# Row turns moved one product ahead of the products that read them, and the message head's later turns put behind its first outputs

## The edit

At the graph layers' products (`t3`, `t4`), the second group of rows is turned after three products instead of four, the third after six instead of eight. At the gate (`t5`) and the router (`t7`) each later group is turned one product earlier. For the q products the first turn moves behind all the down products of the last expert, and the later ones stand one product ahead. In the message head both later turns (`th`) come right after the first four outputs. ScalarE and VectorE get their copies, norms and splits in the matching order. Three further moves are in the diff: the normed rows are stored from ScalarE's queue instead of the sync engine's, where they stood behind the loads of the expert bank, and those loads are started earlier; VectorE makes the low part of the transposed gates before the routing positions instead of after; and GpSimd waits for the stored outputs after the fifth fetch of rows, not before it.

```diff
+EARLIER = (range(0, 3), range(3, 6), range(6, NT))
+def one_ahead(turn, rows):
+    return [x for g in range(3) for x in turned(turn)[g] + [(rows, t) for t in EARLIER[g]]]
...
-       + woven(turned("t3"), turned("wp1")) + all_of("wr1", NT) + ...
+       + one_ahead("t3", "wp1") + all_of("wr1", NT) + ...
-       + woven(turned("t4"), turned("wp2")) + ...
+       + one_ahead("t4", "wp2") + ...
-       + [("wl2", t) for t in range(8)] + turned("t5")[0] + [("wl2", t) for t in range(8, NT)] + [("gl", 0)]
-       + turned("t5")[1] + [("gl", 1)] + turned("t5")[2] + [("gl", 2)] + ...
+       + [("wl2", t) for t in range(8)] + turned("t5")[0] + [("wl2", t) for t in range(8, NT)]
+       + turned("t5")[1] + [("gl", 0)] + turned("t5")[2] + [("gl", 1), ("gl", 2)] + ...
-       + turned("t6")[0] + [(LAST_D, t) for t in GROUPS[2]] + by_group("q", 4)[0]
-       + turned("t6")[1] + by_group("q", 4)[1] + turned("t6")[2] + by_group("q", 4)[2] + ...
+       + [(LAST_D, t) for t in GROUPS[2]] + turned("t6")[0] + [("q", i) for i in range(3)] + turned("t6")[1]
+       + [("q", i) for i in range(3, 6)] + turned("t6")[2] + [("q", i) for i in range(6, 12)] + ...
-       + by_tile("w1")[2] + by_tile("hd")[0] + [("th", 1)] + by_tile("hd")[1] + [("th", 2)] + by_tile("hd")[2]
-       + woven(turned("t7"), by_group("lg", 1)) + [("lgt", 0)]
+       + by_tile("w1")[2] + by_tile("hd")[0] + [("th", 1), ("th", 2)] + by_tile("hd")[1]
+       + turned("t7")[0] + by_tile("hd")[2] + turned("t7")[1] + [("lg", 0)] + turned("t7")[2] + [("lg", 1), ("lg", 2)]
+       + [("lgt", 0)]
...
@@ ScalarE, graph layers (the gate's and the router's copies likewise move one product ahead) @@
                 root(l + 2, 2)
-                h_high(l + 1, range(0, 3))
                 to_cols(f"t{l + 3}", GROUPS[1])
-                h_high(l + 1, range(3, 7))
+                h_high(l + 1, range(0, 6))
                 to_cols(f"t{l + 3}", GROUPS[2])
-                h_high(l + 1, range(7, 10))
+                h_high(l + 1, range(6, 10))
...
@@ ScalarE, message head @@
             root(6, 2)
+            head_rows(0)
             head_relu(2)
-            head_rows(0, 1, 2, 3)
             head_cols(1)
-            head_rows(4, 5)
+            head_cols(2)
+            head_rows(1, 2, 3, 4, 5)
             root(7, 0)
             head_rows(6, 7)
             norm_rows(7, 0)
-            head_cols(2)
+            store_rows(0)
             head_rows(8, 9)
...
@@ VectorE, graph layers @@
                 low_cols(l + 2, f"t{l + 3}", GROUPS[0])
+                for t in range(4, 8):
+                    norm2(t)
                 relu_stats(9)
                 spreads(2)
-                for t in range(4, 7):
+                row_ready(dve, f"bp{l + 1}")
+                h_row(l + 1, 0)
+                scales(l + 2, 2)
+                for t in range(8, NT):
                     norm2(t)
-                scales(l + 2, 2)
-                for t in range(7, NT):
-                    norm2(t)
...
@@ VectorE, last expert's down products @@
                     scales(5, 0)
-                    down(GROUPS[1])
+                    down(range(4, 6))
+                    low_cols(5, "t6", GROUPS[0])
+                    down(range(6, 8))
                     spreads(1)
-                    low_cols(5, "t6", GROUPS[0])
-                    down(GROUPS[2])
+                    down(range(8, 9))
                     scales(5, 1)
+                    down(range(9, 10))
...
@@ VectorE, message head: the later low parts after outputs 0 and 1, not 3 and 7 @@
-                if t in (3, 7):
-                    head_low(1 + t // 4)
+                if t < 2:
+                    head_low(1 + t)
...
@@ VectorE, routing @@
+            split_hidden(2)
+            for i, (c0, w) in enumerate(CH):
+                ...
             dve.wait_ge(rows_stored, 48)
             own(dve.tensor_scalar(tile_i, sloti[0:TP, :], 7, None, ALU.logical_shift_right))
...
-            split_hidden(2)
-            for i, (c0, w) in enumerate(CH):
-                ...
...
@@ sync engine's queue @@
+            sp.wait_ge(mx_full, MJ[("mb", 5)] + 1)
+            load_bank(0, 0)
+            load_bank(0, 2)
+            sp.wait_ge(mx_full, MJ[("th", 2)] + 1)
+            load_bank(0, 4)
             sp.wait_ge(w_used, len(UNITS) - 1)
-            for e in range(0, E, 2):
-                load_bank(0, e)
-            for g in range(3):
-                ...
-                rows_normed(sp, 7, t1)
-                sp.dma_start(d_xg..., R1t[:, t0:t1, :]).then_inc(rows_stored, 16)
+            load_bank(0, 6)
...
@@ GpSimd @@
-            pool.wait_ge(out_stored, 16 * NT)
             for q in range(2 * NS):
                 ...
                 if q + 4 < 2 * NS:
                     fetch_rows(q + 4)
+                if q == 0:
+                    pool.wait_ge(out_stored, 16 * NT)
```

More of the change, by code:

```diff
@@ L118 @@
        + all_of("wr0", NT) + all_of("cnt", 3) + all_of("wp0", NT) + all_of("h0", 1) + all_of("ag0", 12) + all_of("wl0", NT)
-       + woven(turned("t3"), turned("wp1")) + all_of("wr1", NT) + all_of("h1", 1) + all_of("ag1", 12) + all_of("wl1", NT)
-       + woven(turned("t4"), turned("wp2")) + all_of("wr2", NT) + all_of("h2", 1) + all_of("ag2", 12)
-       + [("wl2", t) for t in range(8)] + turned("t5")[0] + [("wl2", t) for t in range(8, NT)] + [("gl", 0)]
-       + turned("t5")[1] + [("gl", 1)] + turned("t5")[2] + [("gl", 2)] + all_of("glt", 1) + all_of("b2", 1)
+       + one_ahead("t3", "wp1") + all_of("wr1", NT) + all_of("h1", 1) + all_of("ag1", 12) + all_of("wl1", NT)
+       + one_ahead("t4", "wp2") + all_of("wr2", NT) + all_of("h2", 1) + all_of("ag2", 12)
+       + [("wl2", t) for t in range(8)] + turned("t5")[0] + [("wl2", t) for t in range(8, NT)]
+       + turned("t5")[1] + [("gl", 0)] + turned("t5")[2] + [("gl", 1), ("gl", 2)] + all_of("glt", 1) + all_of("b2", 1)
        + all_of("u0", 4) + all_of("wb", 6) + [("u0", 4), ("u0", 5)] + all_of("d0", NT)
@@ L125 @@
        + all_of(LAST_U, 4) + [(LAST_D, t) for t in GROUPS[0]] + [(LAST_U, 4), (LAST_U, 5)] + [(LAST_D, t) for t in GROUPS[1]]
-       + turned("t6")[0] + [(LAST_D, t) for t in GROUPS[2]] + by_group("q", 4)[0]
-       + turned("t6")[1] + by_group("q", 4)[1] + turned("t6")[2] + by_group("q", 4)[2] + [("head", i) for i in range(2)] + [("k", i) for i in range(12)]
+       + [(LAST_D, t) for t in GROUPS[2]] + turned("t6")[0] + [("q", i) for i in range(3)] + turned("t6")[1]
+       + [("q", i) for i in range(3, 6)] + turned("t6")[2] + [("q", i) for i in range(6, 12)] + [("head", i) for i in range(2)] + [("k", i) for i in range(12)]
        + [("v", t) for t in range(3)] + [("shift", 0)] + [("dot", i) for i in range(3)]
@@ L732, in stream_pe @@
                     turn_group(f"t{l + 2}", l + 1, g, lambda t: R1t[:, t, :])
-                    for t in GROUPS[g]:
+                    for t in EARLIER[g]:
                         mx_evacuated(pe, (f"t{l + 2}", t))
@@ L740, in stream_pe @@
             for g, (c0, w) in enumerate(CH):
-                if g:
-                    turn_group("t5", 4, g, lambda t: R1t[:, t, :])
+                if g < 2:
+                    turn_group("t5", 4, g + 1, lambda t: R1t[:, t, :])
                 group_in_cols("t5", g)
@@ L797, in stream_pe @@
                     down_jobs(e, w, GROUPS[1])
-                    turn_group("t6", 5, 0, lambda t: R1t[:, t, :])
                     down_jobs(e, w, GROUPS[2])
@@ L825, in stream_pe @@
             Hw, Lw = square(unit())
-            for g in range(3):
[L827 to L831, removed]
+            turn_group("t6", 5, 0, lambda t: R1t[:, t, :])
+            for i in range(12):
+                if i in (3, 6):
+                    turn_group("t6", 5, i // 3, lambda t: R1t[:, t, :])
+                if i % 4 == 0:
+                    group_in_cols("t6", i // 4)
+                cols_job(("q", i), i // 4, i % 4, Hw, Lw)
             unit_done()
@@ L951, in head_turn @@
                 for t in GROUPS[g]:
-                    pe.wait_ge(hg_ready, t + 1)
+                    pe.wait_ge(hg_ready, t + 1 + (g > 1))
                     last = pe.transpose(o[:, TP * t - CH[g][0]:TP * t - CH[g][0] + TP], hg[:, t, :], ident[0:TP, 0:TP])
@@ L976, in stream_pe @@
             head_in(2)
[L977 to L980, removed]
+            head_out(0)
+            head_turn(1)
+            head_turn(2)
+            head_out(1)
+            turn_group("t7", 7, 0, lambda t: R1t[:, t, :])
+            head_out(2)
             unit_done()
             for g, (c0, w) in enumerate(CH):
-                turn_group("t7", 7, g, lambda t: R1t[:, t, :])
+                if g < 2:
+                    turn_group("t7", 7, g + 1, lambda t: R1t[:, t, :])
                 group_in_cols("t7", g)
@@ L1200, in stream_act @@
             norm_rows(4, 1)
+            to_cols("t5", GROUPS[1])
             root(4, 2)
@@ L1203, in stream_act @@
             for g, (c0, w) in enumerate(CH):
-                if g:
```

(80 more changed lines are left out.)

## What the kernel has to compute

```python
x = x + _L0_gnn_ref(xn, ...) + _L0_mix_ref(xn, ...)      # graph layers: relu, norm, @ Wp, @ Wr, aggregate, @ Wl
x = x + _L0_ffn_ref(_layernorm(x), ...)                   # gate: logits = xn @ Wg, top 2 of 8 experts
xn = _layernorm(x)
x = x + _L1_gnn_ref(xn, ...) + _L1_mix_ref(xn, ...)       # q, k, v = xn @ W_qkv.T
#   end of _L1_gnn_ref, the message head:
#     h = message_feats @ W1 + b1
#     h = relu(_layernorm(h, gamma, beta))
#     h = relu(h @ W2 + b2), zero where a row has no edges
x = x + _L1_ffn_ref(_layernorm(x), ...)                   # two routers of 8 experts, top 1, plus a shared expert
```

## Where the time went without the edit

| what | before |
|---|---|
| median of three runs | 1768.37 us (1765.34 to 1768.93) |
| the profiled execution's own time | 1765.68 us |
| its span | 1764.0 us |
| mean granted TensorE clock | 0.954 |
| TensorE matmuls busy | 1574.9 us (89%) |
| VectorE busy | 995.0 us (56%) |
| ScalarE busy | 445.5 us (25%) |
| GpSimd busy | 305.4 us (17%) |
| one matmul of a row product (line 610), 125x512 | 386 ns mean |
| one addition of a product to its rows on VectorE (line 1438), 125x512 | 684 ns mean |
| granted clock, 1499 to 1543 us (one of 40 slices) | 0.6 |

### Profiler output for the unedited kernel

The page is one execution under the profiler, slowest core; times in us unless marked ns, Lnnn a source line. Parts: engine busy times, 40 slices in busy tenths (PEclk is TensorE's granted clock), DMA queues, the critical chain, the costliest instruction groups (busy, mean ns, idle before and its releaser), DMA issues. The chain is left out here.

```text
span 1764.0 us, 23797 instructions
## 1 busy us (share of the span) xinstructions
PE 1574.9 (89%) x8993; PEld 1225.9 (69%) x8993; DVE 995.0 (56%) x1767; ACT 445.5 (25%) x853; POOL 305.4 (17%) x191
## 2 busy tenths in 40 slices
PE   4797977787999989989997999987999999678998
PEld 3686867776777767866775788866767756457765
DVE  6877668787954752386255666674154512643333
ACT  4422111223311220120123242433214101441222
POOL 1000002053111021004001222111211100002665
PEclk8899989997999999999998999999999999688999
DMA  4123224341230010011001010100101321166442
GB/s 148 52 70 101 81 89 162 105 144 44 84 111 24 1 58 33 0 47 65 25 1 48 25 48 25 48 25 24 48 24 55 113 93 50 39 275 237 67 78 44
DMA packets 51754, 123.93 MB, mean 70 GB/s; under 512 B 8033, under 2 KB 28408, under 8 KB 44510
## 3 DMA queue, kind: packets, MB, share of 16 engines
q1 hardware_dynamic: 14979, 67.90, 10.7%
q10 hardware_dynamic: 26810, 44.25, 7.2%
q0 software_dynamic: 9856, 10.28, 3.4%
HBM read 92.87 MB, written 40.22 MB: 75 GB/s over the span
## 5 line engine op out<-in xcount | busy, mean ns | idle before, releaser
L610 PE MATMUL ps<-wslot,XH 128*125 128x512 f32 (+2 forms) x560 | 216.4, 386 | 15.5 <-DVE XL L1433 11.6
L611 PE MATMUL ps<-wslot,XH 128*125 128x512 f32 (+2 forms) x560 | 214.0, 382 | 0.0
L612 PE MATMUL ps<-wslot,XL 128*125 128x512 f32 (+2 forms) x560 | 213.9, 382 | 0.0
L2894 POOL CAST wslot<-arena 128x2048 fp32r<-128x2048 f32 x25 | 49.5, 1979 | 833.0 <-PEq L2970 425.4
L621 PE MATMUL ps<-XH,wslot 128*128 128x500 f32 (+1 forms) x336 | 125.4, 373 | 23.2 <-DVE XL L1433 17.9
L610 PEld LDWEIGHTS ps<-wslot,XH 128*125 128x125 f32 x560 | 105.6, 189 | 42.6 <-DVE XL L1433 13.0
L2252 PE MATMUL ps<-arena 125*128 x1330 | 96.8, 229 | 34.4 <-DVE arena L2526 30.7
L1438 DVE TENSOR_TENSOR arena<-ps,arena 125x512 f32<-125x512 f32 x150 | 98.2, 684 | 50.2 <-PE ps L612 44.9
L668 PE MATMUL ps<-CTr,Hhi 125*128 125x500 f32 (+1 forms) x360 | 125.0, 361 | 0.0
L622 PE MATMUL ps<-XH,wslot 128*128 128x500 f32 (+1 forms) x336 | 123.9, 369 | 0.0
L623 PE MATMUL ps<-XL,wslot 128*128 128x500 f32 (+1 forms) x336 | 123.1, 366 | 0.0
(11 more groups left out here) (447 smaller groups left out, 3099.7 us busy)
## 6 DMA issues: line engine op xcount, KB each, us to landing
arena<-in_units SPq DMA_DIRECT2D x29, 1024.0 KB, 4.7
arena<-in_units SPq DMA_DIRECT2D x8, 2048.0 KB, 12.5
d_w<-arena ACTq DMA_DIRECT2D x10, 625.0 KB
d_wt<-arena ACTq DMA_DIRECT2D x10, 625.0 KB, 4.4
rows<-in_rows ACTq DMA_DIRECT2D x22, 256.0 KB, 4.0
d_kv<-V SPq DMA_DIRECT2D x20, 250.0 KB
arena<-d_kv SPq DMA_DIRECT2D x20, 250.0 KB
arena<-d_wt ACTq DMA_DIRECT2D x2, 2441.4 KB
```

The source lines that it names most:

```text
L610: pe.matmul(o, lhsT=xh[:, k, s], rhs=H4[:, k, 0:nw], start=k == 0, stop=False, skip_group_check=True)
L611: pe.matmul(o, lhsT=xh[:, k, s], rhs=L4[:, k, 0:nw], start=False, stop=False, skip_group_check=True)
L612: last = pe.matmul(o, lhsT=xl[:, k, s], rhs=H4[:, k, 0:nw], start=False, stop=k == K - 1, skip_group_check=True)
```

## On the chip

Faster: a run takes 2.7% less time than it did.

The changed kernel takes 1719.13 us (median of 4 runs, 1718.27 to 1721.35) against 1768.65 us before in the same comparison: a ratio of 0.9725, 95% interval 0.9708 to 0.9742, or 49.5 us less. The spans of the two profiled executions are 1717.1 and 1764.0 us.

What follows compares the result with a forecast made beforehand. TensorE was taken as the busy engine, losing time waiting for turned rows to be split. Site gains summed to 34 us; with a third taken back for new waits, the forecast was 1745 us, range 1728 to 1759.

Steps and rivals of the forecast that it cites:

- 34 us of gains: Over all changed sites: the sum of TensorE's waits expected to go, before new waits come off it.
- The graph layers: Graph layers' products: about two thirds of the 11.6 us wait for low parts should go, 7 us.
- A product of twelve matmuls: Graph layers: 12 matmuls at 0.386 us (4.6 us) behind the second and third turns outlast any wait piece (2.7 us).
- The gate: Routing gate: of 8.4 us in three waits, only the tail of group two can be hidden, say 3 us.
- The q products: First turn behind all down products gives the norm time but leaves the first split bare: 7 of 14.3 us.
- the head and router: Message head: one short split left of 11.1 us, so 8 us gained; router: perhaps 4 of 8.3 us.
- The stored rows and the gates' low part: Waits of 6.3 us (gates' low part) and 5.1 us (VectorE, stored rows) are one delay seen twice: 5 us together.
- I take back a third: All sites: new waits, from norms asked for one product earlier and the last group's unshortened chain, reduce the 34 us.
- The opposite outcome: Early splits block queues; TensorE lacks free banks at five sites, some 8 us each: 1774 us; slower by over 0.2%: 0.08.

## Looking back

### Why the prediction was wrong: the direction right, the size half

**The main cause of the outcome** is that TensorE's waits for turned rows, their norms and the gates' low part fell from 60.0 to about 20 us over all sites, counted with the new waits in their place, with gains beside them that were not priced (matmuls at a higher granted clock, weights rounded sooner), and that the stores and loads were moved along so that most of the lead was kept. Between the two traces TensorE gained 14.5 us at the graph layers, 9.4 at the gate, 8.1 at the q products, 13.6 at the message head and the router and 8.1 in the routing behind them: 53.7 us, and with the 1.0 us lead ahead of the change 54.7. Of this 7.8 us were given back, 1.7 in the attention, where the cause is open, and 6.1 in the routed experts, which leaves the 46.9 us between the two spans. The forecast had 34 us of gains and 11 us given back. Runs that change one part alone exist for the graph layers and for the stores and loads; the shares of the other sites are read from the two traces.

**The graph layers were priced at 7 us, and gave 14.5.** This step failed: the term for these layers was mis-sized. With this part of the change alone the kernel took 1753.11 us, a ratio of 0.9928 (0.9906 to 0.995). The term counted only the waits for low parts, which fell from 11.6 to 5.0 us, as supposed. Two things stood beside them. A wait of 2.9 us for the weights of the following product is gone: GpSimd rounds them only when the last turned group has been split, which in the first of these layers came 33.0 us after the first product before (606.34 to 639.38 us) and 23.4 us after it now (605.30 to 628.73 us). And TensorE's matmuls were busy 385.0 us before and 379.5 us after, because the granted clock rose from a mean of 0.98 to 1.00: in 5 us windows behind the waits it had been 0.68 to 0.77, between the two levels of 1.2 and 2.4 GHz. 6.6 + 2.9 + 5.5 = 15.0 us, against 14.5 measured with a new wait of 0.5 us.

**The clock is no free-standing term.** With the waits of the old order partly filled by matmuls whose results are overwritten, the clock stayed at 1.00 behind the first wait and the next four products took 11.27 us instead of 12.82. The time did not change (ratio 1.0011, 0.9997 to 1.0025), because VectorE made the next low part at the same moment as before. In the change the first product of the second group begins 14.28 us after that of the first (605.30 to 619.58 us), not 17.41: a product stands between the turn and the product that needs its split, and VectorE makes that split behind two of the rows' results instead of four. That the higher clock counts only together with this is what the two runs suggest; the new order at the old clock was not measured. Part of the clock was luck: behind the first split, still bare, it stayed at 1.00 in the first layer and fell to 0.72 in the second (755 to 760 us).

**A product of twelve matmuls was priced at 4.6 us, and takes 2.8.** The 0.386 us that it was worked out from is the mean duration of one matmul, but matmuls overlap: they begin 0.23 us apart (605.87, 606.10 and 606.33 us in the changed kernel), and 36 of them took 8.48 us (605.30 to 613.78 us), 2.83 us for twelve. The Trainium skill, "Trainium Kernel Development and Optimization", section Performance Expectations, says that matmul busy time is a bad metric for how close a kernel is to roofline, because matmuls are pipelined. These starts agree that they are. That a product hides a wait survived by a little luck, since the longest wait to be hidden was 2.7 us; behind the third turn the change puts two products, not one.

**The gate was priced at 3 us, "only the tail of group two can be hidden", and gave 9.4.** This step failed. What held the second group back was the order of the engines' programs. In the kernel before, VectorE made the factors of the second group's norm behind the first group's split, TensorE turned the second group behind the first logits, and ScalarE made the third group's norm and a copy of the first logits before it copied the second turned group. ScalarE's timeline of before:

```profile
924.97 1.52 ACT L1099 ACTIVATE arena<-arena,small 125x512 f32<-125x512 f32 x2 [1.07 <-DVEq L1422]
926.39 0.56 ACT L1207 ACTIVATE BC<-ps 8x500 f32<-8x500 f32 x1
926.86 1.96 ACT L1072 ACTIVATE XH<-ps 128x500 fp32r<-128x500 f32 x4
```

TensorE stood idle for 5.53 us until 930.18 us, and the granted clock was 0.50 from 930 to 935 us. The turn had begun at 922.78 us and ScalarE was done with the second group's norm at 923.71 us, so its order alone held the copy back by some 3 us. In the changed kernel the factors are made before that split, the turn stands ahead of the logits (903.62 us), and the copy comes before the third norm:

```profile
904.27 2.03 ACT L1083 ACTIVATE XH<-ps 128x500 fp32r<-128x500 f32 x4 [1.51 <-PE ps L611]
906.16 0.31 ACT L1078 ACTIVATE small<-small 125x2 f32<-125x2 f32 x1
907.55 1.52 ACT L1110 ACTIVATE arena<-arena,small 125x512 f32<-125x512 f32 x2 [1.07 <-DVEq L1439]
```

The waits for low parts fell from 8.4 to 0.6 us, and the matmuls' busy time from 43.32 to 41.24 us at a clock of 1.00 instead of 0.93. No run has the gate's part of the change alone, so how the 9.4 us divide between the three engines' orders is not shown.

**The q products were priced at 7 us and gave 8.1, and the head and router at 8 and 4 us and gave 9.9 and 3.7**, when the 4.7 us of the router's first turn and its wait are counted with the router in both kernels. These terms were nearly right: 19 against 21.7 us. At the head and router the waits of 11.1 and 8.3 us for low parts became 1.1 us, more than was supposed, and a new wait of 6.0 us for norms came in, which the forecast had foreseen in kind.

**The stored rows and the gates' low part were priced at 5 us, and the moves that go with them are worth about 12.** This step failed too. With all turns changed but the stores, the loads, the low part and GpSimd's wait left as they were, the kernel took 1731.36 us (ratio 0.981, 0.9784 to 0.9836), against 1719.13 us. The price came from the waits of the old schedule, 5.1 and 6.3 us. But the stores stood behind 8 MB of weights and then took some 20 us themselves, so a router that is done sooner waits longer for them: in that run VectorE waited 14.0 us for the rows.

**"I take back a third", 11 us, was the last failed step.** New waits did come at the sites, but the gains above are net of them. What was given back lies elsewhere: the routed experts began 52.8 us ahead and ended 46.9 us ahead, and TensorE's waits for fetched rows grew from 4.2 to 9.5 us. The longest, 8.56 us, is for a fetch that GpSimd issues only after the first scatter, and the scatter waits for the stored outputs. These move at about 130 GB/s, a third of the rate of the weight loads, so outputs that come sooner queue up: with no load beside them the last landed 12.7 us after the last addition, against 9.4 us in the kernel before. Putting the weight loads behind these stores, in two ways, left the time at 1720.08 and 1720.2 us: the loads then ran beside the last stores in the one and beside the fetch in the other, and what they cost is open.

**The opposite outcome** was that splits placed earlier would block VectorE until TensorE ran out of free banks. The trace shows one short wait of that kind, 2.6 us at the q products for an addition of down products on VectorE. In the changed kernel it was no more than that.

### What to carry to other kernels

When a wait is removed, price what stands beside it: the clock of the matmuls that follow, and the work that another engine starts when the waited-for step is done (here the rounding of the next weights); but count the clock only if the next wait is not set by an engine with its own order. Before calling a wait data-bound, read the order of the engines that lead up to it: a copy that stands behind another group's norm is a wait that a reordering can shorten. And a wait for a transfer is priced at its old length only while nothing ahead of it gets faster; when a stage is shortened, look at what the transfer itself waits behind and at the rate at which it moves.

### What the runs showed that was not expected

The granted clock fell on short waits: behind waits of TensorE for the low parts of 1.94 to 2.73 us it was 0.68 to 0.77 in windows of 5 us. Not every such wait did it: behind a first wait of 1.93 us in the changed kernel the clock stayed at 1.00 from 605 to 615 us, where before, behind one of 1.94 us, it was 0.77 and 0.89.

The matmuls of 512 columns here start 230 to 240 ns apart at a granted clock of 1.00, each with its own weight load. The Trainium skill, "TensorE: Matmul & The Clock Gate", section Wait — 56ns, not 53.3ns?, gives 215.7 ns from start to start for back-to-back matmuls of 512 columns at the full clock. For this kernel the measurement decides.

Stores of rows and outputs moved at about 130 GB/s with the 16 DMA engines busy a third of the time, and weight loads at 419 GB/s with them fully busy (0.34 and 1.01 of their time). The outputs' last store was counted as landed 12.7 us after the last addition with no weight load beside it, and 9.4 us after it in the kernel before (1610.25 to 1619.68 us), where such loads ran; from the issue of the first store to the end of the last, both took 27.6 to 27.7 us.
